# Attention with its row maxima as two more rows of the q stacks, placed by transfers, and computed half a step earlier

**Trace summary.** One profiled execution on the slowest core, in us unless ns is written; L12 is line 12 of the kernel. 1 busy time (PEld: TensorE's weight loads), 2 busy tenths in 40 slices (PEclk: granted clock), 3 DMA queues, 4 the chain that ended last, 5 costly groups with the idle time before them and its releaser, 6 DMA issues.

```text
span 416.3 us, 11122 instructions
## 1 busy us (share of the span) xinstructions
PE 373.0 (90%) x3787; PEld 360.5 (87%) x3787; DVE 296.6 (71%) x677; ACT 266.9 (64%) x493; POOL 176.2 (42%) x158
## 2 busy tenths in 40 slices
PE   2889976899999998277999999999999999999895
PEld 2789976888988887277999999999999999999795
DVE  6699977889888988665927558292855739283684
ACT  4389976888888888996625446353545535351695
POOL 3156676877777786566040310404040130400154
PEclk9999996899999999759999999999999999999998
DMA  7558999557758560002041322404132230300022
GB/s 224 172 161 220 259 256 267 148 156 207 194 166 204 153 240 27 28 0 102 2 126 79 101 101 60 142 0 144 57 101 101 89 113 0 100 1 0 22 93 90
DMA packets 39626, 48.95 MB, mean 118 GB/s; under 512 B 3534, under 2 KB 33452, under 8 KB 39596
## 3 DMA queue, kind: packets, MB, share of 16 engines
q1 hardware_dynamic: 37964, 46.99, 37.8%
q10 hardware_dynamic: 1632, 1.57, 1.3%
HBM read 34.79 MB, written 8.39 MB: 104 GB/s over the span
## 4 chain that ended last, share of the span: by engine, by line
PE 71%; DVE 14%; ACT 5%; issue 5%; DMA 2%; DVEq 0%; ACTq 0%; SPq 0%; POOL 0%; POOLq 0%
PE ps L1288 18%; PE ps L1292 18%; PE ps L1290 18%; DVE mneg L991 6%; PE ps L1353 3%; PE ps L1542 3%; PE ps L1605 2%; PE ps L1620 2%; PE ps L1391 1%; PE ps L1392 1%; ACT yrow_hi L898 1%; DMA cin<-in_ctx_dram 1%; PE ps L1454 1%; DMA wraw<-in_L_xattn_Wk_dram 1%; PE ps L1557 1%
## 5 line engine op out<-in xcount | busy, mean ns | idle before, releaser
L595 POOL TENSOR_TENSOR w_lo<-w1raw,w_hi 128x2048 fp32r<-128x2048 f32 x8 | 36.8, 4602 | 131.0 <-ACT w_hi L818 131.0
L576 POOL TENSOR_TENSOR p_lo<-p,p_hi 128x512 f16<-128x512 f32 x64 | 74.5, 1169 | 22.6 <-ACT p_hi L749 22.2
L862 ACT ACTIVATE h<-ps,const_t 128x528 f32<-128x528 f32 x64 | 44.7, 700 | 40.7 <-PE ps L1292 40.7
L1260 DVE TENSOR_SCALAR xsel<-ps,const_t 128x528 f32 (+1 forms) x16 | 12.3, 769 | 59.6 <-PE ps L1292 59.6
L1288 PE MATMUL ps<-xs_hi,w_hi 128*128 128x264 f32 x256 | 51.8, 283 | 3.0 <-DVE xs_lo L1223 2.7
L1288 PE MATMUL ps<-h_hi,w_hi 128*128 128x264 f32 x256 | 52.8, 288 | 0.0
L1290 PE MATMUL ps<-h_lo,w_hi 128*128 128x264 f32 x256 | 52.1, 285 | 0.0
L1292 PE MATMUL ps<-h_hi,w_lo 128*128 128x264 f32 x256 | 52.1, 285 | 0.0
L1290 PE MATMUL ps<-xs_lo,w_hi 128*128 128x264 f32 x256 | 51.9, 284 | 0.0
L1292 PE MATMUL ps<-xs_hi,w_lo 128*128 128x264 f32 x256 | 51.8, 283 | 0.0
L991 DVE TENSOR_REDUCE mneg<-ps 128x4 f32<-128x512 f32 x64 | 43.4, 684 | 5.3 <-PE ps L1353 4.6
(11 more groups left out here) (195 smaller groups left out, 1041.5 us busy)
## 6 DMA issues: line engine op xcount, KB each, us to landing
w1raw<-in_L_ffn_w_dram SPq DMA_DIRECT2D x8, 1024.0 KB, 4.9
w2raw<-in_L_ffn_w_dram SPq DMA_DIRECT2D x8, 1024.0 KB, 5.5
vring<-vparts SPq DMA_DIRECT2D x8, 400.0 KB, 3.5
qk_scratch<-qparts SPq DMA_DIRECT2D x16, 192.0 KB, 2.9
qk_scratch<-kparts SPq DMA_DIRECT2D x16, 192.0 KB, 3.0
qst<-qk_scratch SPq DMA_DIRECT2D x16, 192.0 KB, 2.9
kst<-qk_scratch SPq DMA_DIRECT2D x16, 192.0 KB, 3.4
qst<-qk_scratch SPq DMA_DIRECT2D x16, 128.0 KB, 3.0
```

What stands on the lines that cost most here:

```text
L576: pool.tensor_tensor(p_lo[r][:, heads, :], p32[:, g], p_hi[r][:, heads, :], ALU.subtract).then_inc(plo_ready, 1)
L595: pool.tensor_tensor(w1_lo[:], w1raw[:], f32(w1_hi[:]), ALU.subtract).then_inc(w1lo_ready, 1)
L862: act.activation(h32[m % 2][:], ps[:, 2 * (m % 2):2 * (m % 2) + 2, 0:HALF], ACT.Gelu, bias=b1_col(e, m)).then_inc(gelu_done, 1)
```

**Timings so far.**

| | before |
|---|---|
| median of 3 runs | 418.3 us |
| the profiled execution, its own time | 418.0 us |
| its span, first to last instruction | 416.3 us |
| mean granted TensorE clock | 0.969 |
| TensorE busy | 373.0 us (90%) |
| VectorE busy | 296.6 us (71%) |
| ScalarE busy | 266.9 us (64%) |
| GpSimd busy | 176.2 us (42%) |

**Task.**

```python
scores = einsum('bhqd,bhkd->bhqk', Q, K) / sqrt(16)
attn = softmax(scores, axis=-1)              # each query row less its maximum, exp, divided by the sum
out = einsum('bhqk,bhkd->bhqd', attn, V)
x = x + tanh(g_xattn) * (out @ Wo + bo)
...                                          # layer norm, router, top-k tokens of each expert
x = x + tanh(g_ffn) * experts(layernorm(x))
```

**Patch.** The stacks of q and k get two more rows (`MASKED` is 98). The two of k hold 1.0 and are written once by GpSimd. The two of q hold the high part and the remainder of the negated maxima; ScalarE issues two transfers a block (`place_max`) that put the 16 x 128 numbers of a part, one head to a partition, into one row of the stack. `scores_t` is then one product over 98 rows. All four groups of `scores` and `maxima` of a block come two steps ahead of its `scores_t`; `turn_maxima`, `row_max` and `low_max` move to the beginning of the step ahead.

```diff
-                act.activation(mrow[u % 2][0:NH, :], ps[0:NH, 6, 0:P], ACT.Copy).then_inc(mhi_ready, 1)
+                j, w = shift(i, u, -2)
+                need(act, mask_landed[w], 2 * 16 * (j + 1))
+                act.activation(mrow[u % 2][:, 0, :], ps[0:NH, 6, 0:P], ACT.Copy).then_inc(mhi_ready, 1)
+        def place_max(i, u):
+            b = 4 * i + u
+            if within(b, NB):
+                act.wait_ge(mrow_ready, b + 1)
+                for n in range(2):
+                    act.dma_start(qst[u][ROWS + n:ROWS + n + 1].rearrange("o h t -> o (h t)"), mrow[u % 2][:, n, :]).then_inc(mask_landed[u], 16)
...
         # ScalarE
         def step_b(i, u):
             weights(i, u, 0)
+            if not first:
+                row_max(*shift(i, u, 1))
             high_o(*shift(i, u, -3))
             x2t_out(*shift(i, u, -4), 4, D)
             high_weights(i, u, 0)
+            if not first:
+                place_max(*shift(i, u, 1))
             weights(i, u, 1)
             high_weights(i, u, 1)
             weights(i, u, 2)
-            row_max(*shift(i, u, 1))
...
         # VectorE
             summed = sum_o(*before, 1)
-            maxima(*ahead, 2)
+            row_stats(*routed)
             norm_o(*before, 1, summed)
+            if not (is_known(i) and i == 0 and u == 0):
+                low_max(*ahead)
+            maxima(*further, 0)
             low_o(*out_)
-            maxima(*ahead, 3)
             inverse_o(*back, 0)
             summed = sum_o(*back, 0)
-            row_stats(*routed)
+            maxima(*further, 1)
             norm_o(*back, 0, summed)
-            low_max(*ahead)
-            maxima(*further, 0)
             residual(*out_)
-            maxima(*further, 1)
+            maxima(*further, 2)
+            maxima(*further, 3)
...
         # TensorE
                 if g == 0:
-                    pe.wait_ge(mrow_ready, b + 1)
+                    pe.wait_ge(mask_landed[u], 2 * 16 * (i + 1))
                 need(pe, exp_done, NG * b + g - 1)
                 for h in range(GH):
-                    at = ps[:, g % 2, h * P:h * P + P]
-                    pe.matmul(at, stacked(kst, u, g, h), stacked(qst, u, g, h), start=True, stop=False)
-                    ins = pe.matmul(at, head_row[:, GH * g + h, :], mrow[u % 2][:], start=False, stop=True)
+                    ins = pe.matmul(ps[:, g % 2, h * P:h * P + P], stacked(kst, u, g, h, MASKED), stacked(qst, u, g, h, MASKED),
+                                    start=True, stop=True)
...
             scores_t(i, u, 0)
-            scores(*ahead, 2)
-            scores(*ahead, 3)
+            if not (is_known(i) and i == 0 and u == 0):
+                turn_maxima(*ahead)
             turn_x2(*routed, 4, D)
             turn_o(*out_)
+            scores(*further, 0)
             scores_t(i, u, 1)
             values(*back, 0)
+            scores(*further, 1)
             scores_t(i, u, 2)
-            turn_maxima(*ahead)
             project_o(*out_)
+            scores(*further, 2)
             router_products(*routed)
-            scores(*further, 0)
             scores_t(i, u, 3)
-            scores(*further, 1)
+            scores(*further, 3)
             values(*back, 1)
```

More of the change, by code:

```diff
@@ L37 @@
 PARTS = 3
-LOW_AT = 32
 EPS = 1e-5
 ROWS = (3 + 2 + 1) * DK
+MASKED = ROWS + 2
 VW = PARTS * DK + 1
@@ L168, in build @@
     table_of = keep("table_of", [P, 3], F32)
-    head_sum = keep("head_sum", [P, NH], F32)
-    head_row = keep("head_row", [P, NH, P], BF16)
     x2_all = keep("x2_all", [P, NB, D], F32)
@@ L262, in build @@
     vparts = b_("vparts", [P, NB, NH, VS], BF16)
-    qst = [b_(f"qst{u}", [ROWS, NH // 2, PT], BF16) for u in range(4)]
-    kst = [b_(f"kst{u}", [ROWS, NH // 2, PT], BF16) for u in range(4)]
+    qst = [b_(f"qst{u}", [MASKED, NH // 2, PT], BF16) for u in range(4)]
+    kst = [b_(f"kst{u}", [MASKED, NH // 2, PT], BF16) for u in range(4)]
     p32 = b_("p32", [P, NG, GH, P], F32)
@@ L268, in build @@
     mneg = [b_(f"mneg{r}", [P, NH], F32) for r in range(2)]
-    mrow = [b_(f"mrow{r}", [P, P], BF16) for r in range(2)]
+    mrow = [b_(f"mrow{r}", [NH, 2, P], BF16) for r in range(2)]
     osum = [b_(f"osum{n}", [P, NH // 2, DK], F32) for n in range(2)]
@@ L295, in build @@
     eps_ready, gates_ready, const_tr, const_ready = (sem(n) for n in ("eps_ready", "gates_ready", "const_tr", "const_ready"))
-    w_hi_ready, bo_ready, head_ready = (sem(n) for n in ("w_hi_ready", "bo_ready", "head_ready"))
+    w_hi_ready, bo_ready = (sem(n) for n in ("w_hi_ready", "bo_ready"))
+    own_ready, unit_rows_ready = sem("own_ready"), sem("unit_rows_ready")
+    mask_landed = [sem(f"mask_landed{u}") for u in range(4)]
     wq_lo_ready, wk_lo_ready, wv_lo_ready, wo_lo_ready = (sem(n) for n in ("wq_lo_ready", "wk_lo_ready", "wv_lo_ready", "wo_lo_ready"))
@@ L455, in _ @@
             sp.wait_ge(ready, 2)
+        load_stacks(sp, 0, 2)
         load_values(0, 0)
-        load_stacks(sp, 0, 2)
         store(3, 1)
@@ L519, in _ @@
         pool.memset(ones[:], 1.0)
-        for r in range(2):
-            pool.memset(mrow[r][:], 0.0)
         pool.memset(vparts[:, :, :, VW - 1:], 1.0).then_inc(consts_ready, 1)
@@ L540, in _ @@
         pool.affine_select(out=own_expert[:], in_=own_expert[:], compare_op=ALU.is_ge, fill=0.0, base=CAP - 1,
-                           pattern=[[-CROWS, 3], [0, PARTS], [CAP, NE]], channel_multiplier=-1)
+                           pattern=[[-CROWS, 3], [0, PARTS], [CAP, NE]], channel_multiplier=-1).then_inc(own_ready, 1)
+        pool.wait_ge(own_ready, 1)
+        for u in range(4):
+            step.then_wait(pool.memset(kst[u][ROWS:MASKED], 1.0))
+        pool.sem_inc(unit_rows_ready, 1)
         def v_part(p, n):
@@ L718, in row_max @@
                 act.wait_ge(mt_done, b + 1)
-                need(act, st_done, NG * (b - 1))
-                act.activation(mrow[u % 2][0:NH, :], ps[0:NH, 6, 0:P], ACT.Copy).then_inc(mhi_ready, 1)
+                j, w = shift(i, u, -2)
[7 more added lines that the diff above has]
+                    act.dma_start(qst[u][ROWS + n:ROWS + n + 1].rearrange("o h t -> o (h t)"), mrow[u % 2][:, n, :]).then_inc(mask_landed[u], 16)
         def high_o(i, u):
@@ L751, in step_b @@
         def step_b(i, u):
+            first = is_known(i) and i == 0 and u == 0
             weights(i, u, 0)
+            if not first:
+                row_max(*shift(i, u, 1))
             high_o(*shift(i, u, -3))
@@ L769, in _ @@
         middle_v(NP // 2 - 1, 1)
+        place_max(0, 0)
         act.wait_ge(small_landed, 16 * 6)
         act.activation(tg[:], gates[:], ACT.Tanh).then_inc(gates_ready, 1)
+        row_max(0, 1)
         high_w(3)
+        place_max(0, 1)
         rounds(act, NB // 4, stage_b, tail=1)
@@ L923, in _ @@
         dve.tensor_scalar(half_row[:], ident[:], 0.0, 2.0 / P, ALU.mult, ALU.add)
-        step.then_wait(dve.tensor_tensor(head_sum[:], ident[:, 0:NH], ident[:, LOW_AT:LOW_AT + NH], ALU.add))
-        dve.tensor_copy(head_row[:], head_sum[:].unsqueeze(2).to_broadcast([P, NH, P])).then_inc(head_ready, 1)
         def rows_in(i, r):
@@ L990, in maxima @@
                 dve.wait_ge(s_done, NG * b + g + 1)
-                dve.tensor_reduce(mneg[u % 2][:, GH * g:GH * g + GH], ps[:, 5 + g % 2, :].rearrange("p (h t) -> p h t", h=GH),
+                columns = mneg[u % 2][:].rearrange("p (h c) -> p c h", c=2)[:, g // 2, GH * (g % 2):GH * (g % 2) + GH]
+                dve.tensor_reduce(columns, ps[:, 5 + g % 2, :].rearrange("p (h t) -> p h t", h=GH),
                                   AX, ALU.max, negate=True).then_inc(max_done, 1)
@@ L1044, in low_max @@
                 dve.wait_ge(mhi_ready, b + 1)
-                dve.tensor_tensor(mrow[u % 2][LOW_AT:LOW_AT + NH, :], ps[0:NH, 6, 0:P], mrow[u % 2][0:NH, :],
+                dve.tensor_tensor(mrow[u % 2][:, 1, :], ps[0:NH, 6, 0:P], mrow[u % 2][:, 0, :],
                                   ALU.subtract).then_inc(mrow_ready, 1)
@@ L1097, in row_means @@
                 dve.bn_aggr(mean_var2[:, b, :], stats2[:, b, :]).then_inc(ln2_stats, 1)
+        low_max(0, 0)
+        for g in range(NG):
+            maxima(0, 1, g)
         dve.wait_ge(small_landed, 16 * 6)
@@ L1102, in _ @@
         dve.tensor_scalar(router_rows[:], router_rows[:], router_mean[:, 1:2], None, ALU.subtract).then_inc(router_ready, 1)
-        low_max(0, 0)
-        maxima(0, 1, 0)
-        maxima(0, 1, 1)
+        low_max(0, 1)
         dve.wait_ge(bv_done, 1)
@@ L1338, in _, with stacked @@
         pe.transpose(ps[:, 7, 3 * KD:6 * KD], bias_rows[:, 0, :], ident[0:3 * KD, 0:3 * KD]).then_inc(bias_tr, 1)
-        def stacked(st, u, g, h):
+        def stacked(st, u, g, h, rows):
             c = g // 2
-            return st[u][:, GH * (g % 2) + h, c * S:c * S + S]
+            return st[u][0:rows, GH * (g % 2) + h, c * S:c * S + S]
         def scores(i, u, g):
@@ L1352, in scores @@
                 for h in range(GH):
```

(9 more changed lines are left out.)

**Estimate beforehand.** TensorE was taken to set the 6.10 us attention step; afterwards three limits at 5.5 to 5.8 us gave 5.8. 15 steps saving 0.3 each, first step costing 1.5: 418.3 - 4.5 + 1.5 = 415.3 us, range 410.5 to 421.0.

**Effect.** The kernel now needs 2.6% more time.

The changed kernel takes 428.63 us (median of 4 runs, 426.87 to 430.5) against 418.43 us before: 1.026 times the time before, with a 95% interval of 1.0224 to 1.0296. It is 10.2 us slower.

The account below looks back on a forecast made before the run.

Parts of the forecast that it names:

- TensorE sets the pace, so 0.95 us less of its work shortens the step: Attention steps: TensorE, busy 5.79 of 6.10 us, sets the pace; removing 16 second products takes it to about 4.85.
- VectorE's work stays, 5.49 us is the new floor: Attention steps: VectorE's busy time stays unchanged, so a step cannot fall below 5.49 us.
- Two issues bring ScalarE to 5.7 us, if not to 6.1: Attention steps: two added transfer issues raise ScalarE from 5.31 to about 5.7 us if half hidden under activations, otherwise 6.1.
- the 5.8 of the sum: Attention steps: expected length of 5.8 us each, from three limits at 5.5 to 5.8; 15 steps save 0.3 each.
- A small transfer lands 3.3 us after its issue, 5.7 us into the step: Attention steps: issue ends about 2.4 us in, landing takes 3.3, so 5.7 us before the next step may begin.
- The first step waits for a landing, 1.5 us: First attention step: must now wait for a landing, partly under score products moved ahead of it, costing 1.5 us.
- The expert stage is untouched: Expert stage behind the attention: claimed to be unchanged, with no term in the sum.
- The way to a slower time that was named: Attention steps: full issues behind activations, late landings, 6.4 us a step, 424 us; chance of slower by over 0.5%: 0.25.

**Why the prediction was wrong.**

The main cause of the slower time is the new round trip through DMA: the step now waits for small transfers to land, and some land late, the latest, after 6.2 us, behind two loads of 1 MB. With the same transfers issued but nobody waiting for them the kernel was 5.1 us above the kernel before, in place of 10.2, so the waits for landings cost 5.1 us. The other 5.1 us lie with the units of the k stacks, written by GpSimd at a bad place, the new order and the issues; how they share it is shown only in part. Little stood on the other side of the account: with the second product left out of the kernel before, its order untouched, the time stayed the same, and undisturbed steps of the changed kernel are only 0.1 us shorter than before.

- **TensorE sets the pace, so 0.95 us less of its work shortens the step.** This is the step that failed first. It was read from TensorE's busy time, 5.79 of 6.10 us. With the second product left out of the kernel before and its order untouched, TensorE was busy 4.9 us a step (0.86 less), the full step stayed at 6.1 us, and the kernel took 418.22 us against 417.78. By the chain of that run a round trip held the step: a group of scores, its maxima on VectorE, which frees the bank for the next scores, and at the end the transpose of the maxima, with the output projection and the router products behind it. TensorE was busy within that round trip without being what it waited for. Two things qualify this. In that run's profile the first, emptier steps did become shorter and the last step began 3.0 us earlier, but 2.2 us were lost again behind the attention, with the granted clock at 0.72 in the first 6 us of the expert products. And in the new order the product did count: full steps took 6.3 us with it and 5.8 us without it and without the transfers; why there is not shown.
- **VectorE's work stays, 5.49 us is the new floor.** The work stayed, its time did not. With the new order alone, the second product kept, VectorE was busy 12.49 us in two steps of 12.62, and 10.98 in 12.20 before; the multiplication that normalizes the attention's output now met GpSimd's subtractions and took 0.72 us in place of 0.35. The order alone was 2.8 us slower than before (1.0017 to 1.0116 times). In the changed kernel itself that multiplication took 0.44 us and VectorE was busy 5.4 us of a step of 6.0, so its undisturbed steps are not held there. Without any transfers undisturbed steps came to 5.84 us, still above the floor.
- **Two issues bring ScalarE to 5.7 us, if not to 6.1.** An issue had been put at 0.39 us, from one of 256 KB. These took mostly 0.53 and 0.62 us and left ScalarE idle for 0.66: undisturbed steps were 5.95 us, within these bounds but above the 5.8 of the sum. One issue took 1.46 us, left ScalarE idle for 1.66 and made a step of 6.6. In the whole it is little: without transfers the kernel was only 0.7 us faster than with transfers issued and not waited for, less than the runs resolve.
- **A small transfer lands 3.3 us after its issue, 5.7 us into the step.** The median was 3.3 us; that it agrees is luck, as the figure was taken from 64 KB loads on another engine's queue. In an undisturbed step the second transfer landed 5.2 us into it, where the prediction had 5.7, and left some 0.3 us of room ahead of the next activation. What counts is the slow landings, of 4.3 to 6.2 us, which the prediction had priced at the median. The long steps of the changed kernel (6.6, 6.6, 8.6, 6.8 and 8.3 us) lie together 7.1 us above 5.95, and three of them end on such a landing (the first 6.6, 6.8 and 8.3). The one of 8.3 us ended on a transfer of 4 KB that took 6.2 us behind two expert weight loads of 1 MB; with those loads issued later the step took 5.8, and the kernel 424.68 us, 6.9 above before. The one of 8.6 us began as another wait: `scores` now asks for the next stacks about 3.5 us earlier in the step, and a load of them took 4.6 us. It was there without the transfers too (8.4 us), but not with the new order alone, where the second product was kept.
- **The first step waits for a landing, 1.5 us.** The first step did wait for a landing, of 4.75 us, but that cost nothing that the second step shows: it began at 73.5 us, and at 73.6 with the transfers issued and nobody waiting for them. It was 2.3 us later than before, and 1.6 of that was a cost that the prediction did not have: GpSimd wrote the units for 7.4 us, and VectorE's normalizations beside it took 2.30 us in place of 0.74. Written at the beginning, where GpSimd was idle, the units cost nothing there, the second step began 0.7 us later than before, and the kernel took 424.87 us, 7.8 above before.
- **The expert stage is untouched.** Nearly: it and the router took 0.9 us more in the profile, with a granted clock of 0.72 in the first 6 us of the expert products where it was 1.00 before.
- **The way to a slower time that was named**, issues behind activations, late landings, steps of 6.4 us and 424 us, had the right mechanism in the landings. The steps averaged 6.3 us. But it counted the slow landing as a rule for every step, not as rare long waits, and left out the units and the order; that its mean step came out near is partly luck.

The parts overlap and do not add up to 10.2: landings 5.1, of which the weight loads make the larger part (about 3.3), the units 2.4, the order 2.8 beside a product still in place. What remains open is how much of the 4.4 us that are left without any transfer belongs to the order and how much to the units, as no run had the order with both the units and the second product gone. In the profile of the kernel without transfers 2.8 us of the loss lie ahead of the second step, where the units were written, and none in the 14 steps behind it. Open is also what the half clock adds in the changed kernel: it lasted from about 63 to 83 us, against 66 to 76 us before, and 63 to 77 us without transfers.

**What to carry to other kernels.**

An engine that is busy 95% of a step need not set its length: leave the work out, in the old order, before building anything to replace it; that one run would have shown here that 0.86 us a step of TensorE's work is worth nothing in that order. A transfer inside the loop's round trip is to be priced by its slowest landing under the traffic that is really there (6.2 us here, with a median of 3.3), with an eye to what other queues send at that moment. When an order is changed, look which VectorE instructions with two SBUF operands will now meet GpSimd.

**What the runs showed that was not expected.**

- Writing two rows of 2,048 bf16 units on GpSimd took 1.86 us each time (7.44 for four): 0.91 ns for each element of a row, though only two partitions are written. As 1,024 pairs of 32 bits they took 1.0 us each (3.99 for four).
- A 4 KB transfer issued on ScalarE's queue landed in 2.0 us (median of four) with the weight loads out of the way, in 3.3 in the steps, and in 6.2 behind 2 MB on SyncE's queue; issuing it held ScalarE's sequencer for 0.51 to 1.46 us (median 0.61), where an issue of 256 KB had taken 0.39.
- VectorE's multiplication of two SBUF operands doubled, 346 to 717 ns, where the new order put it beside GpSimd's subtractions.
- TensorE's granted clock fell at about 63 us, behind two microseconds with 0.14 us of work, to 0.50, the lower of its two levels (1.2 GHz), and was still there at 82 us, although TensorE was busy 12.15 of the 14 us from 68 to 82.
